# Decoder layer on one core: one of a step's two pairs of max products is moved ahead of the second score pair

**Trace summary.** The page is one execution under the profiler, slowest core; times in us unless marked ns, Lnnn a source line. Parts: engine busy times, 40 slices in busy tenths (PEclk is TensorE's granted clock), DMA queues, the critical chain, the costliest instruction groups (busy, mean ns, idle before and its releaser), DMA issues. The chain is left out here.

```text
span 1518.0 us, 26960 instructions
## 1 busy us (share of the span) xinstructions
PE 1417.6 (93%) x7502; PEld 1016.7 (67%) x7502; DVE 949.6 (63%) x1425; ACT 725.7 (48%) x1405; POOL 864.8 (57%) x712
## 2 busy tenths in 40 slices
PE   6999999889999999998959999999999999999992
PEld 5878888534444444443347888888888888888882
DVE  2334234777888788789875655565656565656564
ACT  4212221268777877876624424444444444354233
POOL 4435342545586577655558456676667586377522
PEclk9999999989999999999869999999999999999996
DMA  5301003464666666571147456666656577375455
GB/s 200 92 22 52 14 26 49 75 111 66 114 118 90 134 130 91 121 128 46 67 160 213 102 125 161 168 163 157 166 142 169 135 202 171 71 195 141 73 129 173
DMA packets 93407, 180.84 MB, mean 119 GB/s; under 512 B 19064, under 2 KB 21880, under 8 KB 92248
## 3 DMA queue, kind: packets, MB, share of 16 engines
q1 hardware_dynamic: 73800, 133.04, 35.3%
q0 software_dynamic: 18320, 45.59, 16.0%
q10 hardware_dynamic: 1152, 0.52, 0.2%
HBM read 116.04 MB, written 33.47 MB: 98 GB/s over the span
## 5 line engine op out<-in xcount | busy, mean ns | idle before, releaser
L952 DVE TENSOR_REDUCE stage<-ps_a 128x2 f32<-128x1024 f32 x256 | 300.0, 1217 | 71.2 <-PE ps_a L1301 70.6
L750 ACT ACTIVATE probs<-ps_b 128x512 f32<-128x512 f32 x504 | 274.3, 596 | 51.6 <-PE ps_b L1316 47.0
L2090 POOL TENSOR_TENSOR we_split<-we_raw,we_split 128x512 f32 (+1 forms) x192 | 248.8, 1535 | 75.8 <-ACT we_split L2081 74.2
L2484 PE MATMUL ps_y<-we_split,hT 128*128 x900 | 226.2, 400 | 2.7 <-issue 1.6
L2484 PE MATMUL ps_u<-we_split,xT 128*128 x900 | 226.1, 400 | 0.0
L2484 PE MATMUL ps_g<-we_split,xT 128*128 x900 | 218.6, 392 | 0.5 <-POOL we_split L2090 0.5
L2484 PEld LDWEIGHTS ps_g<-we_split,xT 128*128 128x128 f32 x900 | 170.0, 189 | 36.3 <-issue 0.9
L2484 PEld LDWEIGHTS ps_y<-we_split,hT 128*128 128x128 f32 x900 | 164.7, 190 | 34.9 <-issue 3.4
L2230 POOL DMA_INDIRECT scratch_acc<-x_keep,to_rows x75 | 119.6, 1594 | 117.1 <-issue 64.2
L2484 PEld LDWEIGHTS ps_u<-we_split,xT 128*128 128x128 f32 x900 | 163.5, 188 | 32.8
L2290 ACT ACTIVATE hT<-ps_h 128x512 fp32r<-128x512 f32 x75 | 44.7, 595 | 292.8 <-PE ps_h L2456 292.8
(11 more groups left out here) (353 smaller groups left out, 2198.9 us busy)
## 6 DMA issues: line engine op xcount, KB each, us to landing
we_raw<-in_w_expert SPq DMA_DIRECT2D x180, 256.0 KB
stack<-xT_raw SPq DMA_DIRECT2D x192, 128.0 KB, 5.5
we_bias<-in_b_expert SPq DMA_DIRECT2D x16, 768.0 KB, 4.6
stage<-in_w SPq DMA_DIRECT2D x5, 1024.0 KB, 5.3
xT_raw<-in_xT SPq DMA_DIRECT2D x4, 1024.0 KB, 6.8
x_tok<-in_x POOLq DMA_DIRECT2D x16, 256.0 KB, 3.0
stage<-in_ctx SPq DMA_DIRECT2D x7, 512.0 KB, 5.5
late<-o_pair SPq DMA_DIRECT2D x112, 32.0 KB
```

The costliest lines, as they stand in the source:

```text
L750: nc.scalar.activation(probs[:, n % 3, h], src[:], ACT.Exp, scale=DH ** -0.5).then_inc(b_kept, 1)
L952: nc.vector.tensor_reduce(out[:, :, i, k % NC], ps_a[i][:], AX.X, ALU.max, negate=True).then_inc(a_kept[i], 1)
L2090: nc.gpsimd.tensor_tensor(lo, W["raw"][:, k, c], hi, ALU.subtract).then_inc(W["lo"], 1)
L2484: mm = nc.tensor.matmul(out[:], left[:, a, c], w[:, bass.ds(par, 1), k, b, c].squeeze(1), start=(n == 0), stop=(n == len(passes) - 1))
```

**Timings so far.**

| | before |
|---|---|
| median of 3 runs | 1516.45 us (1515.5 to 1519.87) |
| profiled execution, its own time | 1519.72 us |
| its span | 1518.0 us |
| TensorE (PE) busy | 1417.6 us, 93% |
| VectorE (DVE) busy | 949.6 us, 63% |
| ScalarE (ACT) busy | 725.7 us, 48% |
| granted TensorE clock, mean | 0.966 |
| PE, DVE, ACT busy from 530 to 580 us | 48.05, 42.02, 39.41 of 50 us |

**Computes.**

```python
q = jnp.einsum('oc,bct->bot', Wq, target) + bq[None, :, None]
k = jnp.einsum('oc,bcs->bos', Wk, source) + bk[None, :, None]
v = jnp.einsum('oc,bcs->bos', Wv, source) + bv[None, :, None]
...
dot = jnp.einsum('bhdt,bhds->bhts', q, k) / math.sqrt(HEAD_DIM)
mask = target_mask[:, :, :, None] * source_mask[:, :, None, :]
dot = mask * dot - (1.0 - mask) * NEG
amap = jax.nn.softmax(dot, axis=-1) * mask
out = jnp.einsum('bhts,bhds->bhdt', amap, v)
```

**Patch.** In a step, the first of the two `scores_max` calls is issued ahead of `scores(n, 1)`; the second stays behind it. Nothing else differs.

```diff
                 if s % NC == 1 and n // NC + 1 < NG * B:
                     turn_max(n // NC + 1)
+                if n + LEAD < N:
+                    scores_max(n + LEAD, 0)
                 scores(n, 1)
                 if n + LEAD < N:
-                    scores_max(n + LEAD, 0)
                     scores_max(n + LEAD, 1)
                 if s == 0 and b >= 3:
                     logits(b - 3)
```

**Estimate beforehand.** TensorE was taken to set the cross-attention's pace, ScalarE's exponentials just behind. 1516.5 us before, plus 30.4 for longer steps, minus 5 for VectorE catching up, gave about 1542 us, range 1526 to 1549.

**After the run.** Slower: a run takes 0.72% more time than it did.

| | before | after |
|---|---|---|
| median of 8 runs | 1517.4 us (1515.5 to 1521.65) | 1528.05 us (1522.51 to 1538.95) |
| ratio, 95% interval | | 1.0072 [1.0048, 1.0096] |
| profiled execution, its own time | 1519.72 us | 1529.29 us |
| its span | 1518.0 us | 1527.6 us |
| first to last `values` of the cross-attention | 437.4 us | 445.8 us |

The kernel became 0.72% slower, by 10.65 us. Of the 9.6 us between the two spans 8.4 lie in the cross-attention.

A forecast was written before the change was run, and what follows sets the result against it.

The forecast's parts named there:

- The direction and the mechanism: Cross-attention: slower, chance 0.90; the moved max pair starts exponentials 0.285 us later, and their end sets the next score pair.
- The release of a bank: Score ring, cross-attention: about 0.15 us from the end of a step's exponentials to the start of the waiting pair.
- the size of the growth: Cross-attention steps: 0.285 us minus slack each; 80 x 0.255 = 20.4 us plus 35 x 0.285 = 10.0 us, sum 30.4 us.
- 35 others: Changed steps without a projection: some 10 with a transposition, about 25 with nothing; 0.285 us each, 10.0 us.
- nothing is awaited: Ahead of the second score pair: values products already cover the first exponentials, so the max pair, about 0.285 us, delays them.
- The slack of 0.03 us: Projection steps of the cross-attention: time to spare before the wait for the last exponential's bank shows, only 0.03 us.
- The credit for VectorE: Max products waiting 10.2 us for VectorE's reductions in the cross-attention: half, 5 us, taken back.
- the two reasons given: Why VectorE catches up in the cross-attention: longer steps and a first max pair that comes sooner; together 5 us.

**Why the prediction was half right.**

In each step of the cross-attention TensorE does two score pairs, whose results ScalarE's exponentials read from a ring of three banks, two max pairs, which VectorE reduces, the products of `values`, and mostly a block such as a projection. A step is counted here from one start of `values` to the next; an ordinary one has a projection and no transposition of the maxima.

**Main cause of the slowdown.** The moved pair delays the step's second score pair, hence its last two exponentials, and the next step's first pair waits for a ring bank that the last of them frees. The ordinary step grew from 3.23 to 3.42 us. With the last two exponentials cut to half their width the changed order took 3.23 to 3.24 us a step and 1516.7 us in all, the order of before 3.23 and 1517.7: the ordinary step's growth is gone. (The totals are equal on balance: steps without a block still grew, from 2.49 to 2.73 us, and projection steps with a transposition of the maxima shrank from 3.62 to 3.44.) With both max pairs ahead of the second score pair a step took 3.65 us and the kernel 1553.9 us. In an ordinary step the order of instructions on TensorE costs nothing by itself.

**The direction and the mechanism** were forecast so. The release of a bank was put at 0.15 us; in the kernel after a step's exponentials end at 514.63 us and the pair that waited starts at 514.77, 0.14 later. The 1528.05 us measured lie inside the range of 1526 to 1549, 2 us from its low end, but the kernel grew by 10.65 us where about 25 had been forecast.

**The step that failed** was the size of the growth: "the step grows by 0.285 minus what slack it had", 0.255 us for all 80 steps with a projection and 0.285 for 35 others, 30.4 us. Over the 95 regular steps, without the long ones and the last batch element, the growth was 13.7 us. Three things were wrong in it.

- The steps with a transposition of the maxima were counted like the others. They grew by nothing in 13 projection steps (3.66 and 3.65 us on the mean) and by 0.8 us in the other 12 counted, where about 7 us had been forecast. In them the second score pair already waited for its banks before the change (from 519.76, the end of the transposition, to 519.88), so "nothing is awaited" there was false. The moved pair went into that wait and pushed the score pair back by 0.15 us instead of 0.33. These steps are about 6 us of the miss, the largest of the three parts.
- An ordinary step grew by 0.20, not 0.255 us. When the second score pair comes behind a max pair, the next products start 0.23 us after it; behind `values` they started after 0.34. So the exponentials start 0.43 us behind the pair's start instead of 0.53, and of the 0.34 us that the moved pair takes there 0.25 reach them (from `values` to the exponentials 1.52 us before, 1.77 after); some slack took the rest.
- The slack of 0.03 us was read from batch elements whose projections are split into passes (0.90 us of products). In the first batch element the block takes 1.06 us, and five such steps grew by no more than 0.05 us. The 35 others are 32 in the program, 12 with a transposition of rows and 20 with no block, which is 1 us.

**The credit for VectorE** was 5 us, half of the 10.2 us that max products waited for it. That was nearly right: the waits fell to 4.0 us, and seven long steps with such a wait gave 6.1 us back. Of the two reasons given, longer steps and a pair that comes sooner, only the first is shown. With the order of before and one product of each step doubled (ordinary step 3.46 us) the waits fell to 3.7 us; in the changed order with the exponentials cut (3.23 us) they were 10.5, with the same cut in the order of before 9.8. Three more long steps gave 2.1 us back, which the forecast did not have: two had waited for a DMA and one had run partly at TensorE's lower clock level. Whether that belongs to the change is not shown.

Together 13.7 - 8.3 us, the logits steps unchanged, 1.6 us in the first counted step, at the lower clock level, and 1.4 us net in the last batch element make the 8.4 us by which the cross-attention grew in the profiled pair.

On the difference between 0.34 and 0.23 us, the Trainium skill, "TensorE: Matmul & The Clock Gate", section "The mechanism", says that a weight load overlaps products in flight only where the row groups differ. The trace of the kernel after does not bear that out as a rule: a load over all 128 rows starts at 513.90, while products over the same 128 rows, started at 513.67, run until 514.17. What it shows is that the two products of a pair use rows from 0 and from 64, and that the distance is 0.34 us where a pair borders on products over all 128 rows (512.77 to 513.11, 513.34 to 513.67) and 0.23 us where pair follows pair (513.11 to 513.34). What costs the 0.1 us stays open.

**Open:** the wide scatter of the kernel after (16 us over 8 runs, against 6) goes with the granted clock, from 1522.5 us at 0.968 to 1539.0 us at 0.958; which instructions move the clock was not tried.

**What to carry to other kernels.**

When two engines take turns through a ring of buffers, time the loop from producer to consumer and back (here score pair, two exponentials, release: 1.66 us behind the change) and set it against the work that fills it. Here work moved ahead of the producer came on top of the loop, while work behind it was free as long as the loop was longer. Do this for every kind of step: the same edit cost 0.20 us in one kind, 0.24 where no block filled the loop, and nothing where a wait already stood at the new place. And when a late engine makes some steps long, expect a general slowdown to be partly paid back there: here 6.1 us of 13.7.

**What the runs showed of the hardware.**

- A pair of half-height products costs 0.23 us of TensorE time among its like and 0.34 us next to full-height ones (over all 128 rows), so the same four max products and two score products took 0.91 us in one order and 0.90 in the other.
- Cutting two exponentials from 512 to 256 columns shortened the two together from 1.09 to 0.66 us.
- Splitting the wait for two banks let the first product go early, but brought the changed order only 0.08 us a step, since `values` then came 0.54 us behind the pair's start instead of 0.44.
